# Norm steps spread over more units, and gathered rows turned by a DMA: a change to a two-layer kernel with a mixer, an MLP and 16 routed experts

## The chip, the cores and the metric

The kernel runs on one core of a Trainium2 chip. The metric is the device time of one execution in microseconds; the kernel before takes 1593.85 us (median of 3 runs, 1592.38 to 1593.87). Engines are named as in the profile: PE is TensorE's matmuls and PEld its weight loads, DVE is VectorE, ACT is ScalarE, POOL is GpSimd, SP is SyncE, which here only issues DMAs.

## The reference, cut to what matters

The input is 2048 tokens of width 512. A layer norm and an RMS norm lead into the mixer and the MLP; a second layer norm leads into a mixture of experts in which each token goes to the best 6 of 16, beside one shared expert.

```python
def mixer_and_mlp(x):                       # x: (2048, 512), 4 sequences of 512
    h = rmsnorm(x)
    xp, z = split(h @ W_in.T)               # 1024 + 1024
    x = x + (silu(causal_conv4(xp) + conv_b) * silu(z)) @ W_out.T
    h = rmsnorm(x)
    return x + relu(h @ W_mlp1.T) @ W_mlp2.T          # 2048 hidden

def experts(f):
    probs = softmax(f @ gate_w.T)                      # 16 experts
    idx = top_k(probs + gate_b, 6)
    y = sum over e of probs[e] * ((silu(f@w1[e].T + b1[e]) * (f@w3[e].T + b3[e])) @ w2[e].T + b2[e])
    return y + (silu(f@ws1.T + bs1) * (f@ws3.T + bs3)) @ ws2.T + bs2   # experts 352 wide, shared 704

x = x + mixer_and_mlp(layernorm(x))
x = x + experts(layernorm(x))
```

## The kernel before, in words

Every matmul is done on f16 halves: an f32 operand is split into a high part and the rest (low), and three passes (high by high, high by low, low by high) replace one product. Weights arrive as f32 in `staged`, ACT writes the high half (`split_high`, L932) and DVE the low one (`split_low`, L1133). Weights of the mixer, the MLP and the first shared units stay in SBUF; those of the 16 experts (64 pieces) and of two shared units (4 pieces) are written back to HBM as halves (`e_split`, `s_split`) to be read again later.

The tokens are four blocks (b) of 512. `plan()` writes out one order of steps by hand, and each engine walks through that list and picks its own part. The unit of work is U, an up-projection of one chunk for one block: 24 matmuls of 128x512 (L668), put into one of two slots of the PSUM `ring`. Its down-projection D (L679: 12 matmuls in the mixer and shared phases, 24 in the MLP) adds to `downs` two or three units later. Units 0 to 31 are the mixer (a first group of four chunks for each of the blocks, then a second group), 32 to 63 the MLP, 64 to 79 the first part of the shared expert; the last 8 units come after the routed experts. In the mixer phase a unit asks of ACT two copies out of PSUM and two Silus and a copy (L1044, L1047, L1051, L1069, L1075), and of DVE three convolution steps, a product and a low half (L1199, L1213, L1217).

Between units lie steps: "stats" and "squares" take statistics (DVE, L1141 and L1184) with a square root on ACT right after them (L895); "norm" and "scale" work out scales on DVE and then scale the rows on ACT into `nat` (L906, L1009); T turns `nat` into `xt`, 8 transposes on PE (L711), then a high half on ACT (L1032) and a low half on DVE (L1483), and goes through the same two ring slots as U; "center" writes the layer-normed rows back to `acc`; "final" is the second layer norm of a block, whose rows are stored to `f_rows` in f32; G and P are the gate and the ranks; "places" works out on DVE where each token's row stands in the slot table (L1319, L1321), and "slots" the table of slots (ends with L1389).

The routed experts are 111 slots of 128 token rows. POOL gathers the rows of slot s from `f_rows` by an indirect DMA (L611), PE turns them in four transposes to PSUM (`slot_rows`, L766), ACT and DVE make the halves `xs` (L962, L1394), PE does 24 up matmuls (L777), DVE and ACT the bias, Silu and product (L1404, L967, L1407, L1411), PE turns the product (L786), ACT and DVE halve it (L972, L1416), PE does 9 down matmuls (L796), ACT weights the rows (L979) into one of two buffers of `yout`, and POOL adds them to `sums_at` in HBM by an indirect DMA (L631). A scatter waits for the one before it to have landed, and L979 of a slot waits for the scatter of two slots before, since `yout` has two buffers. PE's order in a slot is:

```python
slot_hidden(s - 1)                 # L786, 3 transposes
slot_up(s, i)                      # L777, 24 matmuls
slot_rows(s + 1, i + 1, landed)    # L766, 4 transposes
slot_down(s - 1, i - 1)            # L796, 9 matmuls
```

ACT's order is the halves of slot s-1, the Silu of s, the rows of s+1, then the weighting of s-1. An expert's halves are loaded into one of three buffers (L492, L493, L499) as soon as the expert three before it is done.

Of the kernel before, what the change touches and what calls it, by code (L numbers as in the profile page):

```python
# [5 lines left out]
F32 = mybir.dt.float32  # L6
# [7 lines left out]
P = 128  # L14
# [3 lines left out]
NB = 4  # L18
# [35 lines left out]
FIRST_PIECE, MIX_PIECES = 8, 24  # L54
# [4 lines left out]
PEELED = 1  # L59
FIRST = 6  # L60
LAG = 5
PAIRS = 8


def plan():
# [19 lines left out]
    before, after = ({n: [] for n in range(ahead + 2)} for _ in range(2))  # L85
# [6 lines left out]
    for b in range(1, NB):  # L92
        after[at[MIX, 0, b, 0] + 1].append(("center", b))
        u = at[MIX, 0, b, 0]
        before[u - 2].append(("T", 0, b, 0))
        before[u - 1].append(("T", 0, b, 1))
    for b in range(NB):
        last = at[MIX, 1, b, 3]
        after[last + 3].append(("squares", 1, b))
        after[last + 3].append(("scale", 1, b))  # L100
        before[last + 5].append(("T", 1, b, 0))
        before[last + 6].append(("T", 1, b, 1))
# [5 lines left out]
        after[last + 6].append(("places", b))  # L108
    after[at[MLP, 1, NB - 1, 3] + 7].append(("slots",))
    for group in range(3):  # L110
        for j in range(4):
            after[16 * group + 3 * j + 3].append(("split", 4 * (group + 1) + j))
# [3 lines left out]
    for p in range(N_PIECES):  # L116
        late = p - MIX_PIECES
        u = FIRST_PIECE + p if late < 0 else at[MLP, 0, 0, 0] + late * 31 // (N_PIECES - MIX_PIECES)
# [14 lines left out]
    steps = [("stats", 0), ("norm", 0), ("split", 0), ("T", 0, 0, 0), ("T", 0, 0, 1), ("consts", 0), ("split", 1)]  # L133
# [7 lines left out]
    steps += down(ahead - 2) + [("RT", 0)] + down(ahead - 1) + [("RU", 0), ("RT", 1)]  # L141
# [11 lines left out]
def layer(nc, x, w_mix, w_mlp, w_shared, w_moe, b_moe, conv, gate_w, gate_b, out_bias, out):  # L153
# [27 lines left out]
    f_rows = nc.dram_tensor("f_rows", [T + P, D], F32, kind="Internal").ap()  # L181
# [7 lines left out]
    with ExitStack() as ctx:  # L189
# [71 lines left out]
        xs = moe[:, 0:4 * D].rearrange("p (i a n) -> p i a n", i=2, a=2)  # L261
        hid = moe[:, 4 * D:4 * D + 4 * HP].rearrange("p (i a n) -> p i a n", i=2, a=2)
        ga = moe[:, 4 * D + 4 * HP:4 * D + 4 * HP + 2 * HE].bitcast(F32)
        un = h32[:, 0:HP]
        xrow, yout = rows[:, 0, 0:2], rows[:, 0, 2:4]
# [12 lines left out]
        rows_loaded = [sem(f"rows_loaded{i}") for i in range(2)]  # L278
# [16 lines left out]
        r_xt = sem("r_xt")  # L295
        r_xhi = sem("r_xhi")
        r_xs = sem("r_xs")
# [23 lines left out]
        final_ready = sem("final_ready")  # L321
        gate_high = sem("gate_high")
# [83 lines left out]
        def _(sp):  # L406
# [44 lines left out]
            def store_f(b):  # L451
                sp.wait_ge(final_ready, b + 1)
                sp.dma_start(f_rows[b * TB:(b + 1) * TB, :].rearrange("(t p) d -> p t d", p=P), nat
                             ).then_inc(stored, 16)

            def clear_sums():
# [5 lines left out]
                sp.dma_start(f_rows[T:T + P, :], zeros[:, 0:D]).then_inc(zeroed, 16)  # L462
# [53 lines left out]
            for step in steps:  # L516
# [15 lines left out]
                elif kind == "slots":  # L532
# [29 lines left out]
        def _(pool):  # L562
# [32 lines left out]
            pool.wait_ge(filled, 2 * t_item(2, NB - 1, 1) + 2)  # L595
            pool.wait_ge(stored, 16 * NB)
# [5 lines left out]
            def gather(s, i, free):  # L602

                column = pool.value_load(slot_row[0:1, bass.ds(s * TABLE, 1)], min_val=0, max_val=COLUMNS - 1)
                if free is not None:
                    pool.wait_ge(r_xt, free)
# [5 lines left out]
                    xrow[:, i % 2, :], None, f_rows,  # L612
# [1010 lines left out]
```

## Time and profile before

| | us |
|---|---|
| median of 3 runs | 1593.85 (1592.38 to 1593.87) |
| the profiled execution, its own time | 1596.95 |
| its span in the profile | 1595.3 |
| PE busy | 1516.4 (95%) |
| DVE busy | 816.4 (51%) |
| ACT busy | 595.9 (37%) |
| POOL busy | 413.8 (26%) |

A row of the timeline gives start, duration, engine, line, operation, output and input, how many instructions, and in brackets how long the engine had been idle before and what ended that. In the windows table the columns are each engine's busy time with its instruction count, the granted clock of TensorE (1.00 is the higher of its two levels, 2.4 GHz), the share of the 16 DMA engines' time in use, and GB/s. "To landing" is the time from the start of the issuing instruction to the arrival of the transfer.

### The profile page before, as it was taken

What the parts mean: (1) busy time and instruction counts of PE and PEld (TensorE: products, weight loads), DVE (VectorE), ACT (ScalarE), POOL (GpSimd) and SP (SyncE); (2) the same over time, 40 slices, a digit from 0 to 9 for tenths busy, and PEclk for the clock granted to TensorE, in tenths of its full rate; (3) what the DMA queues carried; (4) which work ended last, traced back from release to release, by engine and by line L of the source; (5) the groups of instructions that cost most, each with busy time, mean ns of one, the idle gap of its engine ahead of it and who ended that gap; (6) DMA issues with size and microseconds to landing.
All of it is one profiled execution on the core that took longest, in us unless ns stands there. A gap on an engine that the chain in (4) does not pass through costs nothing.

```text
span 1595.3 us, 26790 instructions
## 1 busy us (share of the span) xinstructions
PE 1516.4 (95%) x8356; PEld 825.5 (52%) x8357; DVE 816.4 (51%) x1534; ACT 595.9 (37%) x898; POOL 413.8 (26%) x446
## 2 busy tenths in 40 slices
PE   4999988999999999998999999899889999999998
PEld 2444434444444444443456666566556666666653
DVE  6677677755443566666244444344334444444435
ACT  4676566643222443331133333233223333333321
POOL 0000000000000006547024444344434444444410
PEclk8999999999999999998999999999999999999999
DMA  6115444458654554102255645786964664444444
GB/s 208 41 53 175 173 153 142 154 202 311 221 182 159 200 173 150 48 28 77 75 158 85 147 85 85 196 209 147 283 179 83 133 162 85 81 85 84 79 86 158
DMA packets 84389, 220.79 MB, mean 138 GB/s; under 512 B 11893, under 2 KB 12917, under 8 KB 83305
## 3 DMA queue, kind: packets, MB, share of 16 engines
q1 hardware_dynamic: 56232, 161.15, 29.5%
q0 software_dynamic: 28096, 58.84, 20.4%
q8 instruction: 37, 0.61, 0.2%
q14 instruction: 24, 0.19, 0.0%
HBM read 140.16 MB, written 79.79 MB: 138 GB/s over the span
## 4 chain that ended last, share of the span: by engine, by line
PE 78%; DMA 9%; DVE 7%; ACT 4%; issue 2%; POOLq 1%; POOL 0%; DVEq 0%; ACTq 0%
PE ring L668 24%; PE ring L777 20%; PE downs L679 16%; PE downs L796 11%; DMA sums_at<-rows,pair_now 8%; PE ring L766 2%; PE ring L786 2%; PE ring L711 1%; DVE stats L1141 1%; DVE tmp L1199 1%; ACT rows L906 1%; DVE acc L1520 1%; PE ring L688 0%; DVE weights L1133 0%; ACT weights L932 0%
## 5 line engine op out<-in xcount | busy, mean ns | idle before, releaser
L668 PE MATMUL ring<-xt,weights 128*128 128x512 f16 x2016 | 464.1, 388 | 18.7 <-DVE tmp L1199 15.8
L777 PE MATMUL ring<-weights,moe 128*128 x2664 | 416.3, 313 | 1.7 <-POOLq L621 1.1
L668 PEld LDWEIGHTS ring<-xt,weights 128*128 128x128 f16 x2016 | 199.9, 100 | 263.3 <-issue 20.4
L777 PEld LDWEIGHTS ring<-weights,moe 128*128 128x128 f16 x2664 | 260.1, 98 | 131.1 <-issue 3.8
L679 PE MATMUL downs<-weights,hidden 128*128 128x512 f16 x1392 | 313.8, 379 | 0.9 <-DVE acc L1520 0.9
L590 POOL DMA_INDIRECT place_at<-pair_i,table_i x96 | 97.6, 1016 | 614.9 <-DVE table_i L1330 586.8
L796 PE MATMUL downs<-weights,moe 128*128 x999 | 237.0, 383 | 16.7 <-DVE moe L1416 16.7
L679 PEld LDWEIGHTS downs<-weights,hidden 128*128 128x128 f16 x1392 | 136.0, 98 | 165.5 <-issue 1.7
L631 POOL DMA_INDIRECT sums_at<-rows,pair_now x111 | 177.5, 1599 | 146.9 <-ACT rows L979 110.8
L1416 DVE TENSOR_TENSOR moe<-ring,moe 128x384 f16<-128x384 f32 x111 | 61.9, 558 | 246.1 <-ACT moe L972 246.1
L796 PEld LDWEIGHTS downs<-weights,moe 128*128 128x128 f16 x999 | 98.4, 99 | 113.2 <-issue 21.9
L979 ACT ACTIVATE rows<-downs,pair_now 128x512 f32<-128x512 f32 x111 | 76.3, 687 | 209.2 <-PE downs L796 109.9
L611 POOL DMA_INDIRECT rows<-f_rows,pair_now x111 | 114.7, 1034 | 90.1 <-POOL pair_now L607 86.0
L967 ACT ACTIVATE moe<-moe 128x352 f32<-128x352 f32 x111 | 55.1, 496 | 192.6 <-DVE moe L1404 192.6
L1407 DVE SCALAR_TENSOR_TENSOR h<-ring,staged 128x352 f32<-128x352 f32 x111 | 58.1, 523 | 107.0 <-PE ring L777 106.9
L1199 DVE SCALAR_TENSOR_TENSOR tmp<-xpad,convp,tmp 128x512 f32<-128x512 f32 x96 | 72.1, 751 | 53.8 <-ACT tmp L1047 42.8
L962 ACT ACTIVATE moe<-ring 128x512 f16<-128x512 f32 x111 | 66.0, 594 | 87.8 <-PE ring L766 87.7
L1496 DVE SCALAR_TENSOR_TENSOR hidden<-ring,hidden 128x1024 f16<-128x1024 f32 x32 | 39.1, 1222 | 115.8 <-ACT hidden L1056 115.8
L1133 DVE SCALAR_TENSOR_TENSOR moe<-staged,moe 128x1088 f16<-128x1088 f32 (+1 forms) x68 | 85.6, 1267 | 23.9 <-ACT moe L932 22.3
L1404 DVE SCALAR_TENSOR_TENSOR moe<-ring,staged 128x352 f32<-128x352 f32 x111 | 58.2, 525 | 62.0 <-PE ring L777 52.4
L1056 ACT ACTIVATE hidden<-ring 128x1024 f16<-128x1024 f32 x32 | 32.7, 1021 | 148.2 <-PE ring L668 148.2
L932 ACT ACTIVATE moe<-staged 128x1088 f16<-128x1088 f32 (+1 forms) x68 | 73.2, 1087 | 27.1 <-DMA staged<-w_moe 22.0
(187 smaller groups left out, 1160.4 us busy)
## 6 DMA issues: line engine op xcount, KB each, us to landing
staged<-w_moe SPq DMA_DIRECT2D x64, 544.0 KB, 4.8
e_split<-moe SPq DMA_DIRECT2D x64, 544.0 KB, 3.4
weights<-e_split SPq DMA_DIRECT2D x16, 1408.0 KB, 7.5
weights<-e_split SPq DMA_DIRECT2D x16, 768.0 KB, 6.8
staged<-w_mlp SPq DMA_DIRECT2D x8, 1024.0 KB, 6.0
staged<-w_mix SPq DMA_DIRECT2D x8, 768.0 KB, 5.3
staged<-b_moe SPq DMA_DIRECT2D x16, 352.0 KB, 8.3
rows<-x SPq DMA_DIRECT2D x4, 1024.0 KB, 7.6
```

The source lines that it names most:

```text
L590: pool.indirect_dma_start(place_at, bass.IndirectOffsetOnAxis(ap=table_i[:, b, t, k:k + 1].bitcast(U32), axis=0), pair_i[:, b, t, k, :], N ...
L611: pool.indirect_dma_start(xrow[:, i % 2, :], None, f_rows, bass.IndirectOffsetOnAxis(ap=pair_now[:, i % PAIRS, 0:1].bitcast(U32), axis=0)) ...
L631: pool.indirect_dma_start(sums_at, bass.IndirectOffsetOnAxis(ap=pair_now[:, i % PAIRS, 0:1].bitcast(U32), axis=0), yout[:, i % 2, :], None ...
L668: mm = pe.matmul(ring[:, 2 * slot + m, :], w_of(pw, w0, P), rows_t(px, k), start=(k == 0 and n == 0), stop=(k == KD - 1 and n == 2))
L679: mm = pe.matmul(downs[:, t, :], hidden[:, hslot, ph, c, t * P:(t + 1) * P], w_of(pw, UP + c * D, D), start=(first and c == 0 and n == 0), ...
L777: mm = pe.matmul(ring[:, m, 0:HE], xs[:, i % 2, px, k * P:(k + 1) * P], expert(j, (2 * k + m) * HE, HE, pw), start=(k == 0 and n == 0), st ...
L796: mm = pe.matmul(downs[:, i % 2, :], hid[:, i % 2, ph, c * P:(c + 1) * P], expert(j, EUP + c * D, D, pw), start=(c == 0 and n == 0), stop= ...
L932: act.activation(dst, staged[:, i % 2, 0:cols], ACT.Copy, scale=WS).then_inc(w_high, 1)
L962: act.activation(xs[:, i % 2, 0, :], ring[:, 2, :], ACT.Copy).then_inc(r_xhi, 1)
L979: act.activation(yout[:, i % 2, :], downs[:, i % 2, :], ACT.Copy, scale=pair_now[:, i % PAIRS, 1:2].bitcast(F32)).then_inc(r_y, 1)
L1133: dve.scalar_tensor_tensor(out=low, in0=staged[:, i % 2, 0:cols], scalar=WS, in1=high, op0=ALU.mult, op1=ALU.subtract).then_inc(w_ready, 1)
L1199: ins = dve.scalar_tensor_tensor(out=tmp[:, u % 2, :], in0=xpad[:, u % 2, tap:tap + TB], scalar=convp[:, cc, tap:tap + 1], in1=tmp[:, u % ...
```

## The change

- The norm steps come in four parts placed at different units: statistics, the square root on ACT (a step "root" before the next unit), the scales on DVE (in the middle of a unit), and the scaling of rows on ACT (step "nat"). T steps of the first two norms go ahead of the downs that are due at a unit, one or more units later than before. "center" moves from one unit behind a block's first unit to four.
- "places" becomes three steps behind successive units, "slots" two.
- The 12 weight splits for the mixer's second group and the MLP that were at every third unit go to a list of units. Of the 68 pieces, 12 instead of 24 are split in the mixer phase, at listed units, and 56 instead of 44 in the 31 units from 32 on.
- `f_rows` holds each row as an f16 high half and an f16 low half (the same 2 KB). "final" gets two more operations over a block, a copy to f16 on ACT and a subtraction on DVE, each 128x2048, and the store waits for the second.
- In the slots, the four transposes on PE and the two halving operations of ACT and DVE go. Instead ACT issues one DMA that turns the 128x1024 f16 row buffer into eight 128x128 blocks, two slots ahead; there are four buffers for the gathered rows and four for the turned ones, and a gather waits for the turn four slots before it instead of for PE's transposes.

```diff
-    after[0] += [("stats", 1), ("split", 2)]
-    after[1] += [("norm", 1), ("split", 3), ("consts", 1)]
-    after[2].append(("center", 0))
+    after[0] += [("split", 2), ("stats", 1)]
+    before[1].append(("root", 2))
+    mid[1] += [("norm", 1), ("split", 3)]
+    mid[2].append(("nat", 0, 1))
+    after[5].append(("consts", 1))
     for b in range(2, NB):
-        after[at[MIX, 0, b, 0] - 5].append(("stats", b))
-        after[at[MIX, 0, b, 0] - 4].append(("norm", b))
+        u = at[MIX, 0, b, 0] - 3
+        after[u - 1].append(("stats", b))
+        before[u].append(("root", 2))
+        mid[u].append(("norm", b))
+        after[u].append(("nat", 0, b))
...
     for b in range(NB):
-        last = at[MIX, 1, b, 3]
-        after[last + 3].append(("squares", 1, b))
-        after[last + 3].append(("scale", 1, b))
-        before[last + 5].append(("T", 1, b, 0))
-        before[last + 6].append(("T", 1, b, 1))
+        u = at[MIX, 1, b, 3] + 5
+        after[u].append(("squares", 1, b))
+        before[u + 1].append(("root", 1))
+        mid[u + 1].append(("scale", 1, b))
+        after[u + 1].append(("nat", 1, b))
+        first[u + 3].append(("T", 1, b, 0))
+        first[u + 4].append(("T", 1, b, 1))
...
-        after[last + 6].append(("places", b))
-    after[at[MLP, 1, NB - 1, 3] + 7].append(("slots",))
+        for part in range(3):
+            after[last + 6 + part].append(("places", b, part))
+    for part in range(2):
+        after[at[MLP, 1, NB - 1, 3] + 9 + part].append(("slots", part))
+    for w, u in enumerate((7, 11, 13, 15, 19, 21, 25, 29, 35, 38, 41, 44)):
+        after[u].append(("split", 4 + w))
...
-        steps += due[n] + before[n] + [("U", n, inside.get(n) if n >= mixed else None)]
+        steps += first[n] + due[n] + before[n] + [("U", n, inside.get(n) if n >= mixed else None)] + mid[n]
...
-            def slot_rows(s, i):
-
-                act.wait_ge(r_xt, s + 1)
-                act.activation(xs[:, i % 2, 0, :], ring[:, 2, :], ACT.Copy).then_inc(r_xhi, 1)
+            def turn_rows(s, i, landed, free):
+
+                act.wait_ge(rows_loaded[i % TURNS], landed)
+                if free is not None:
+                    act.wait_ge(r_up, free)
+                act.sem_inc(turning, 1)
+                act.dma_start_transpose(xs[:, i % TURNS], xrow[:, i % TURNS, :]).then_inc(x_turned[i % TURNS], 16)
...
                         centered(acc[:, b], nat, small[:, 4, :], small[:, 5, :]).then_inc(final_ready, 1)
+                        act.wait_ge(final_ready, b + 1)
+                        act.activation(frow[:, :, 0, :], nat, ACT.Copy).then_inc(f_high, 1)
...
                         center()
+                        dve.wait_ge(f_high, step[1] + 1)
+                        dve.tensor_tensor(frow[:, :, 1, :], nat, frow[:, :, 0, :], ALU.subtract).then_inc(f_low, 1)
...
-            def slot(s, i, landed):
+            def slot(s, i, turned):
 
                 slot_hidden(s - 1)
-                slot_up(s, i)
-                if landed is not None:
-                    slot_rows(s + 1, i + 1, landed)
+                slot_up(s, i, turned)
                 slot_down(s - 1, i - 1)
```

## Rows read from the trace of the kernel before

**Rows 1.** The chain that ended last, shares of the span by engine.

```profile
PE 78%; DMA 9%; DVE 7%; ACT 4%; issue 2%; POOLq 1%; POOL 0%; DVEq 0%; ACTq 0%
```

**Rows 2.** Timeline of PE from the first unit on.

```profile
16.12 13.05 PE L668 MATMUL ring<-xt,weights 128*128 128x512 f16 x48 [0.71 <-DVE xt L1483]
40.51 1.94 PE L711 MATMUL ring<-ident,rows 128*128 128x128 f32 x8 [11.34 <-ACT rows L906]
...
129.31 5.35 PE L668 MATMUL ring<-xt,weights 128*128 128x512 f16 x24 [1.14 <-DVE tmp L1199]
```

**Rows 3.** The chain over the mixer's last units: start, us, what.

```profile
299.90 2.59 PE downs L679 x12
...
323.27 0.87 PE ring L711 x8
...
331.92 5.18 PE ring L668 x24
```

**Rows 4.** Timeline around a "squares" and "scale" step, units 22 to 24.

```profile
229.81 1.90 ACT L932 ACTIVATE weights<-staged 128x2048 f16<-128x2048 f32 x1
...
236.33 7.01 PE L668 MATMUL ring<-xt,weights 128*128 128x512 f16 x24 [4.96 <-DVE tmp L1199]
```

**Rows 5.** Timeline behind two "final" steps, blocks 0 and 3.

```profile
544.31 1.22 DVE L1496 SCALAR_TENSOR_TENSOR hidden<-ring,hidden 128x1024 f16<-128x1024 f32 x1 [3.90 <-ACT hidden L1056]
...
546.75 5.34 PE L668 MATMUL ring<-xt,weights 128*128 128x512 f16 x24
...
685.41 5.35 PE L668 MATMUL ring<-xt,weights 128*128 128x512 f16 x24 [1.52 <-DVE tmp L1227]
```

**Rows 6.** Timeline of PE behind "slots".

```profile
742.55 0.61 PE L696 MATMUL downs<-weights,hidden 128*128 128x512 f16 x1 [5.05 <-DVE hidden L1243]
```

**Rows 7.** Timeline of POOL between the table and the slots.

```profile
800.96 0.18 POOL L607 COPY pair_now<-rows 128x2 int32 x1 [29.91 <-PE ring L766]
```

**Rows 8.** The chain in the slots: first up, one slot, the end.

```profile
804.38 3.58 PE ring L777 x24
...
1401.33 3.58 PE ring L777 x24
1404.91 0.44 PE ring L766 x4
...
1407.62 3.58 PE ring L777 x24
...
1526.63 5.18 PE ring L668 x24
```

**Rows 9.** Windows table, a quiet stretch of the slots (8 slots).

```profile
1350.00:1400.00 50.00, 50.00 (x321) 32.27 (x320) 21.57 (x41) 17.29 (x32) 22.30 (x24) 1.00 0.46 84
```

**Rows 10.** Scatter (L631), slots between 1300 and 1400 us.

```profile
DMA to landing us min/median/max: 4.5/4.8/4.9
```

**Rows 11.** The chain where scatters end last, three of them.

```profile
1052.40 4.92 DMA sums_at<-rows,pair_now
...
1058.12 4.73 DMA sums_at<-rows,pair_now
...
1116.69 7.34 DMA sums_at<-rows,pair_now
```

**Rows 12.** DMA issues: output and input, queue, count, KB each, us to landing.

```profile
weights<-e_split SPq DMA_DIRECT2D x16, 1408.0 KB, 7.5
...
f_rows<-rows SPq DMA_DIRECT2D x4, 1024.0 KB, 4.3
...
slot_dram<-slot_i SPq DMA_DIRECT2D x1, 2.5 KB, 1.7
```

**Rows 13.** Timeline of ACT in one slot.

```profile
1403.90 0.50 ACT L967 ACTIVATE moe<-moe 128x352 f32<-128x352 f32 x1 [1.78 <-DVE moe L1404]
...
1407.41 0.69 ACT L979 ACTIVATE rows<-downs,pair_now 128x512 f32<-128x512 f32 x1 [1.42 <-PE downs L796]
```

**Rows 14.** Timeline of SP, the issue of one load.

```profile
1265.61 0.54 SPq L492 DMA_DIRECT2D weights<-e_split  x1
```

More of the change, by code:

```diff
@@ L58 @@
 TABLE = 5
-PEELED = 1
-FIRST = 6
+PEELED = 2
+FIRST = 13
 LAG = 5
 PAIRS = 8
+TURNS = 4
+TURNED_AHEAD = 2
 def plan():
@@ L116, in plan @@
     for p in range(N_PIECES):
-        late = p - MIX_PIECES
-        u = FIRST_PIECE + p if late < 0 else at[MLP, 0, 0, 0] + late * 31 // (N_PIECES - MIX_PIECES)
+        late = p - len(MIX_PIECES)
+        u = MIX_PIECES[p] if late < 0 else at[MLP, 0, 0, 0] + late * 31 // (N_PIECES - len(MIX_PIECES))
         if u in inside:
@@ L131, in plan @@
         due[u + (3 if u <= mixed else 2)] += down(u)
-    steps = [("stats", 0), ("norm", 0), ("split", 0), ("T", 0, 0, 0), ("T", 0, 0, 1), ("consts", 0), ("split", 1)]
+    steps = [("stats", 0), ("root", 2), ("norm", 0), ("split", 0), ("T", 0, 0, 0), ("T", 0, 0, 1), ("consts", 0), ("split", 1)]
     for n in range(ahead):
@@ L140, in plan @@
         steps += after[n]
-    steps += down(ahead - 2) + [("RT", 0)] + down(ahead - 1) + [("RU", 0), ("RT", 1)]
+    steps += down(ahead - 2) + down(ahead - 1) + [("RU", 0)]
     tail = [("RH", N_SLOTS - 1), ("U", ahead, None), ("RD", N_SLOTS - 1), ("U", ahead + 1, None)]
@@ L277, in layer @@
         w_loaded = [sem(f"w_loaded{i}") for i in range(2)]
-        rows_loaded = [sem(f"rows_loaded{i}") for i in range(2)]
+        rows_loaded = [sem(f"rows_loaded{i}") for i in range(TURNS)]
+        x_turned = [sem(f"x_turned{i}") for i in range(TURNS)]
+        turning = sem("turning")
         sums_loaded = [sem(f"sums_loaded{i}") for i in range(2)]
@@ L531, in _ @@
                     store_f(step[1])
-                elif kind == "slots":
+                elif kind == "slots" and step[1]:
                     load_table()
@@ L980, in slot_sums, with slot @@
                                scale=pair_now[:, i % PAIRS, 1:2].bitcast(F32)).then_inc(r_y, 1)
-            def slot(s, i, free):
+            def slot(s, i, free, t=None):
                 slot_hidden(s - 1, i - 1)
                 slot_silu(s)
-                if not isinstance(s, int) or s + 1 < N_SLOTS:
-                    slot_rows(s + 1, i + 1)
+                ahead, j = s + TURNED_AHEAD, i + TURNED_AHEAD
+                if not isinstance(s, int):
+                    turn_rows(ahead, j, t * (PAIRS * 16 // TURNS) + 16 * (j // TURNS + 1), s + (TURNED_AHEAD - TURNS + 1))
+                elif ahead < N_SLOTS:
+                    one_turn(ahead)
                 slot_sums(s - 1, i - 1, free)
@@ L995, in walk @@
                         split_high(step[1])
-                    elif kind == "stats":
-                        root(2)
-                    elif kind == "squares":
-                        root()
-                    elif kind == "norm" and step[1]:
-                        b = step[1]
-                        nat_free(0, b)
-                        scales_here()
-                        centered(acc[:, b], nat, norms[:, b, 2, :], norms[:, b, 3, :]).then_inc(nat_ready, 1)
-                    elif kind == "scale":
-                        b = step[2]
-                        scales_here()
-                        for t in range(NT):
-                            ins = act.activation(nat[:, t, :], acc[:, b, t, :], ACT.Copy, scale=small[:, 5, t:t + 1])
-                        ins.then_inc(nat_ready, 1)
+                    elif kind == "root":
+                        root(step[1])
+                    elif kind == "nat":
+                        _, n, b = step
+                        nat_free(n, b)
+                        scales_here()
+                        if n == 0:
+                            centered(acc[:, b], nat, norms[:, b, 2, :], norms[:, b, 3, :]).then_inc(nat_ready, 1)
+                        else:
+                            for t in range(NT):
+                                ins = act.activation(nat[:, t, :], acc[:, b, t, :], ACT.Copy,
+                                                     scale=small[:, 5, t:t + 1])
+                            ins.then_inc(nat_ready, 1)
                     elif kind == "center":
```

152 lines of the change are left out of this document (71 added, 81 removed).

## The prediction

> **What bounds the kernel now.** I read the chain that ended last first: PE holds 78% of the span, DMA 9%, DVE and ACT 11% together [rows 1]. The kernel is bound by PE with two kinds of holes: places in the first 340 us and around 540 to 750 us where PE waits for ACT and DVE, and places in the slots where the chain runs through scatters. So a DVE or ACT operation that goes is worth something only where it stands in a hole, while a PE instruction that goes counts wherever PE is the chain. I then read the timeline for the first units, the chain for the rest, and the windows and landings for the slots.
>
> **Head: norms in four steps, splits moved.** At the full clock a unit is 5.18 us of ups and, in the mixer, 2.59 us of downs, and a T step is 0.87 [rows 3]. From 16.12 to 129.31 PE does 11 ups, 9 downs and 6 T: 11 x 5.18 + 9 x 2.59 + 6 x 0.87 = 85.5 us of a stretch of 113.2, so 27.7 are lost [rows 2]. Some 17 of these lie at the start: the clock is still low (13.05 instead of 10.36 for two ups), PE idles 11.34 before the first T of block 1, and what follows runs slow. The other 10.7 come later. From 129.31 to 331.92 come 23 ups, 23 downs and 6 T, 178.7 + 5.2 = 183.9 us of 202.6: 18.7 lost [rows 2, 3]. That loss is three copies of one pattern: ACT stands in its queue waiting for the statistics, then scales rows and splits weights (1.90 us), and only then comes to the next unit; PE waits 4.96 us and the next ups take 7.01 instead of 5.18 at a lowered clock [rows 4].
>
> The new order puts the square root, the DVE scales and the row scaling behind different units. No work is taken out but 12 pieces, and each unit then has at most some 3 us more than its own on ACT, against the 7.77 of PE. I take five sixths of 10.7 + 18.7, 24 us. At the very start T of block 1 now stands behind the third unit, so PE does three units and then waits; ACT reaches the rows of block 1 only after the evacuation of that unit, about 44 us. The fourth unit then starts about 48 instead of 52, worth 3 us. Head: -27. From both sides: 0 if each wait only moves to another place, -45 if all of what is lost in both stretches goes.
>
> **More pieces in the MLP.** 56 instead of 44 pieces in 31 units. PE is fully busy there, and ACT and DVE have more than half their time free, which covers 12 copies and 12 subtractions. What is not covered is the load of a piece: where it is late, ACT stands in front of the next unit. I take +3, with 0 and +12 as bounds (12 pieces, 1 us each).
>
> **"final" grows.** ACT's copy of 128x2048 to f16 costs 1.90, as the split of that size [rows 4]; DVE's subtraction about twice the 1.22 of 1024 columns, 2.4 [rows 5]. Both stand in the queues in front of the hidden halves of the unit after. For block 0 the DVE half would end at 545.5 + 1.9 + 1.5 = 548.9 (the subtraction ends 2.4 after the copy, in which ACT does its next high half), and PE, which starts its ups at 546.75 without a wait, would start 2.1 later; in block 3 PE waits 1.52 already [rows 5], and all of ACT's 1.9 comes on top. Four blocks at 2 to 3.5 us: +10. Lower bound 0, if the units behind have slack; upper bound 4 x 4.3 = +17.
>
> **"places" and "slots" in parts.** Behind "slots" PE waits 5.05 us, and the downs then run slowly: 0.61 a matmul instead of 0.32, about 3 us more over the group [rows 6]. In two parts each is shorter than a unit's 7.77. Gain 8; bounds 0 and -12. The last "places" ends two units later, up to 15 us; POOL stands idle 29.91 us between its first gathers and the slots, so this is covered [rows 7]. If that cover were gone, each us would delay the first slot. The first turn is issued by ACT behind the last half unit and PE waits for its landing; some +2.
>
> **The slots.** From 804.38 to 1526.63 are 722.3 us for 111 slots; a quiet slot is 1407.62 - 1401.33 = 6.29, of which 0.44 is the four transposes that go [rows 8]. 111 x 6.29 = 698, so some 24 us are lost where expert loads run. I count about 147 us of stretches in which scatters, not PE, are the chain; the other 575 us are 91 quiet slots. If PE stays the bound there, they save 91 x 0.44 = 40.
>
> Three things can take that back. ACT's issue comes first: the turn stands between the Silu (ends 1404.40) and the weighting (starts 1407.41) [rows 13], a hole of 3.0 us, 2.5 in a slot of 5.85. Behind it the next halves have about 2 us of slack before PE's downs need them. So an issue below about 4.3 us costs PE nothing. An issue by SP takes 0.54 [rows 14]; if the eight blocks cost that each, it is 4.3. I take 2, and nothing on the path; the bounds are 0.54 and 4.3. Landing is covered too: two slots ahead is over 9 us, and the gather is up to four slots ahead.
>
> The second is the scatter. Its landing takes 4.8 us [rows 10], and when scatters are the chain the next one starts 5.72 after (1058.12 - 1052.40), 0.8 beyond the landing of 4.92 [rows 11]. So the scatters allow one slot per 4.8 + 0.8 = 5.6 us, and PE will want one per 5.85: 0.25 of slack is left of today's 0.69. The DMA engines are 46% busy in quiet slots [rows 9], and the turn adds 256 KB to the same engines. A load of 1408 KB (to landing 7.5) stretches a scatter to 7.34, by 2.5 us [rows 11, 12]. By bytes 256 KB stretch it by 0.46; if they cost what a gather or scatter of 256 KB costs (0.46 x 6.29 / 2 = 1.45 us of all engines) and half of it hits the scatter, as 2.5 of about 5 does, 0.7. I take 0.5. Then a slot takes 5.6 + 0.5 = 6.1, not 5.85, and the quiet slots save 91 x 0.19 = 17 of the 40.
>
> The third is the stretches where the engines are full: 256 KB more for each of about 20 slots. A store of 1024 KB lands in 4.3, so 256 KB are at most 1.1 us [rows 12]; at 0.6 each, +12. Slots: -5; bounds -40 and +25 as long as the turn is no dearer than a gather.
>
> A quiet slot has 46% of the engines' time in use [rows 9], and a store moves 1024 KB in 4.3 us [rows 12]. The Trainium skill (DMA: Bandwidth & Descriptors, the table with the effective bandwidth of a transposing DMA) gives 261 GB/s, so the turn would be about 1.0 us of the engines, an estimate from that page; the trace has no such DMA. By it the sum would come out as above.
>
> **Sum** against the span of 1595.3: -27 + 3 + 10 - 8 + 2 - 5 = -25, so 1570. The profiled execution's own time (1596.95) is 1.65 above its span and 3.1 above the median of 1593.85, so -25 on the median is 1569. Each unit that is delayed is followed by a stretch at a lower clock, which I have priced only in the head; for that I add 2 and say 1571.
>
> **Rivals.** *The turn is free* (B): the scatter's landing stays under 5.05, PE is the bound at 5.85. For it: the engines are half idle. The slots save 38, the sum is -58 and the time 1536. *The turn stretches the scatters beyond 0.69 us* (C): then a quiet slot is longer than today's 6.29 whatever PE saves, by 1 us for each us of stretch. For it: the turn is issued in the stretch in which the scatter is in flight. At 1.3 us of stretch it is 91 x 0.6 = +55 and some +12 in full stretches, against -20 elsewhere: 1641. The time passes that of before from a stretch of about 0.8 (91 x 0.1 + 12 = 21). *The turn is slow itself* (D): if the eight blocks go one behind another, each at least the 1.7 us in which the smallest DMA lands [rows 12], a slot is 13.6 us; from 5.85 on every us costs 111. At 10 us per slot that is 111 x 3.7 = +410, against -20 elsewhere 1984. Against it: no reason in the trace that blocks of one DMA should not overlap. The Trainium skill (VectorE: DVE Perf Modes, The three transpose paths) prices one 128x128 block by DMA at 1309 ns and says to use TensorE where PSUM will do; eight would be 10.5 us, an estimate from that page. The trace can't decide between the two pages. *The waits of the head only move* (E): the head gives 5 and the rest is as above: -5 + 3 + 10 - 8 + 2 - 5 = -3, 1591.
>
> **How the numbers follow.** A (the sum) 0.46, B 0.15, C 0.18, D 0.10, E 0.11. Within 0.2% of before, 3.2 us, is what a measurement of this kernel can hardly tell from no change. Faster: A 0.43, B 0.15, E 0.06, 0.64; within: A 0.01, C 0.01, E 0.03, 0.05; slower: C 0.17, D 0.10, A 0.02, E 0.02, 0.31. A alone reaches from 1550 to 1592. The range reaches into B and C, 1528 to 1650, and leaves out D and the ends of B and C.
>
> **What the profile after would show.** Head: PE's 32nd mixer unit some 25 us earlier, no row of 5 us before L1199. "final": PE waits of 2 to 4 us behind the ups after it, four times. Slots: the period of L777 in a quiet stretch, 5.85 (B), 6.1 (A), over 6.29 (C), near 10 (D); the landing of the scatter 5.3 in A and over 5.5 in C; the DMA share above 0.6. What would make me wrong: an ACT issue of over 4.3 us, a turn that holds up the other queues for longer than its bytes, or a late first turn.

## The result, and the profile after

The changed kernel takes 1633.53 us (median of 4 runs, 1621.23 to 1651.9) against 1593.12 (1589.29 to 1593.87) for the kernel before in the same session: ratio 1.0229, 95% interval 1.0189 to 1.0268. Ratios here and below leave out slow executions, over 1.5% above the fastest of the same kernel: here 1651.9 us, which is the profiled one. The forecast was 1571 and faster; it is 2.3% slower. The profile has a span of 1650.2 us (the other three are 1619.6, 1627.9 and 1635.8), so its slots are at the long end, and what is read from it is held against the profile of the turn alone (span 1620.8) below.

The first thing to read is the chain that ended last, by engine and by line.

```profile
PE 45%; DMA 33%; DVE 10%; ACT 6%; issue 4%; POOLq 1%; SPq 0%; DVEq 0%; ACTq 0%
DMA sums_at<-rows,pair_now 26%; PE ring L683 18%; PE downs L694 10%; PE ring L785 9%; PE downs L804 5%; DMA staged<-w_moe 3%; DMA moe<-rows 3%; DVE moe L1145 2%; DVE acc L1529 1%; ACT rows L908 1%; PE ring L726 1%; DVE stats L1153 1%; PE ring L794 1%; ACT moe L934 1%; DMA staged<-w_shared 1%
```

PE held 78% of it before [rows 1]; now it is 45%, and the scatters alone hold 26%. The DMA queues of the whole run follow (packets, MB, share of the 16 engines' span), first before, then after. `q1` carries what SP issues, among it the weight loads, and is the same in both; `q0` carries gathers and scatters; `q10` is ACT's queue and carries the turns.

```profile
q1 hardware_dynamic: 56232, 161.15, 29.5%
q0 software_dynamic: 28096, 58.84, 20.4%
```

```profile
q0 software_dynamic: 28096, 58.84, 22.3%
q10 hardware_dynamic: 117216, 29.11, 13.9%
```

A turn is 117216 / 111 = 1056 packets of 248 B on average, and takes 0.139 x 1650.2 / 111 = 2.07 us of all 16 engines, where my bound was the 1.45 of a gather. That is a mean over two quite different numbers. First a quiet stretch, one without weight loads, 1500 to 1550 us, queues and landings, and the windows of two more quiet stretches (columns as in [rows 9]):

```profile
q0 software_dynamic: 1841, 4.36, 58.1%
q10 hardware_dynamic: 8784, 2.18, 30.2%
...
sums_at<-rows,pair_now POOLq DMA_INDIRECT x9, 4.7
```

```profile
850.00:900.00 50.00, 50.00 (x310) 30.79 (x309) 17.75 (x35) 13.57 (x26) 24.80 (x27) 1.00 0.80 136
950.00:1000.00 50.00, 50.00 (x309) 30.54 (x308) 18.33 (x35) 13.57 (x26) 23.45 (x25) 1.00 0.74 138
```

Then the stretch of 1000 to 1200 us, in which most experts are loaded:

```profile
q1 hardware_dynamic: 5604, 21.24, 38.7%
q0 software_dynamic: 4698, 10.98, 33.7%
q10 hardware_dynamic: 23107, 5.75, 29.8%
...
staged<-b_moe SPq DMA_DIRECT2D x9, 352.0 KB, 17.7
sums_at<-rows,pair_now POOLq DMA_INDIRECT x22, 7.1
```

```profile
1050.00:1100.00 50.00, 37.05 (x224) 22.10 (x223) 12.66 (x24) 9.38 (x18) 14.63 (x15) 0.92 1.00 210
1150.00:1200.00 50.00, 35.73 (x179) 19.49 (x177) 10.44 (x20) 7.82 (x15) 14.62 (x15) 0.83 1.12 187
```

Where nothing is loaded, a turn takes 0.302 x 50 / 8.32 = 1.8 us of the engines between 1500 and 1550 us and 1.5 between 850 and 900 (9056 packets, 26.0%), PE is busy for 49 to 50 of 50 us and the scatter lands in 4.7 to 4.9 as before [rows 10]. Beside the loads it takes 0.298 x 200 / 21.9 = 2.7 us; the engines' share reaches 1.00 and more (over 1.00 the packets' times overlap), PE is busy for 36 to 37 of 50 us, and its clock falls to 0.83. In these 200 us the kernel before does 29 scatters and this one 22; the turn alone does 23, with 2.6 us of the engines for a turn (24288 packets, 29.4%), so this is not peculiar to the slowest execution. The chain there is made of scatters:

```profile
1077.16 7.00 DMA sums_at<-rows,pair_now
...
1084.97 16.75 DMA sums_at<-rows,pair_now
...
1137.25 15.65 DMA sums_at<-rows,pair_now
...
1162.64 16.58 DMA sums_at<-rows,pair_now
```

In the kernel before, the chain of the same 200 us has scatters of 4.7 to 10.9 us, so [rows 11] doesn't show the longest:

```profile
1162.86 10.94 DMA sums_at<-rows,pair_now
```

What ACT waits for over the slots (total, times, longest) shows the same, first before, then after:

```profile
ACT rows L979 <- DMA sums_at<-rows,pair_now: 99.3, 33, 8.1
```

```profile
ACT rows L988 <- DMA sums_at<-rows,pair_now: 277.1, 67, 14.5
```

And PE's waits over the whole run, after:

```profile
PE ring L785 <- DMA moe<-rows: 68.9, 13, 10.2
PE downs L804 <- DVE staged L1425: 23.0, 19, 3.8
PE ring L726 <- DVE place L1318: 16.2, 3, 7.9
PE ring L726 <- DVE rows L1186: 11.6, 1, 11.6
```

The first is a turn that lands late (54.6 us in 9 waits in the turn alone), the third is new and lies behind "final".

The spans split at five landmarks: the start of the first 48 downs of the MLP, the gates of blocks 0 and 3, the first up of slot 0, the end of the slots. Every kernel has 68.8 to 68.9 us behind the slots. The last column is the slots' length less 111 periods of PE's own, 6.29 us where PE turns the rows and 5.85 where it doesn't: the time that the slots take beyond PE.

| profiled run | MLP's downs | gate 0 | gate 3 | slots begin | slots' length | beyond PE |
|---|---|---|---|---|---|---|
| before (span 1595.3) | 337.1 | 568.4 | 701.3 | 804.2 | 722.2 | 24.0 |
| after (1650.2) | 323.8 | 568.0 | 715.7 | 809.6 | 771.8 | 122.5 |
| schedule alone (1578.4) | 320.7 | 563.5 | 696.2 | 790.1 | 719.5 | 21.3 |
| turn alone (1620.8) | 336.2 | 569.5 | 713.1 | 816.5 | 735.5 | 86.2 |
| ranks first (1628.1) | 322.3 | 567.5 | 714.9 | 808.9 | 750.4 | 101.1 |
| 24 pieces early (1605.8) | 321.2 | 556.2 | 697.8 | 791.7 | 745.2 | 95.9 |
| half turn (1609.8) | 324.2 | 568.2 | 715.9 | 809.9 | 731.1 | 81.8 |
| before, light loads (1567.9) | 334.9 | 566.1 | 699.2 | 802.2 | 696.9 | -1.3 |
| after, light loads (1544.5) | 324.1 | 568.8 | 716.7 | 810.7 | 665.0 | 15.7 |
| schedule, 24 pieces (1569.7) | 321.2 | 554.3 | 686.4 | 780.4 | 720.5 | 22.3 |
| before, idle turn (1660.9) | 335.3 | 566.5 | 700.6 | 804.1 | 788.0 | 89.8 |
| before, idle copy (1599.6) | 334.7 | 566.0 | 699.0 | 802.0 | 728.8 | 30.6 |
| before, idle pieces (1594.2) | 336.0 | 567.2 | 701.8 | 803.9 | 721.5 | 23.3 |

So the 55 us of the profiled pair are -13.3 in the mixer, +12.9 in the MLP until gate 0, +14.8 between the gates, -9.0 until the slots, and +49.6 in the slots. The slots of the four profiles with whole turns and full loads run from 735.5 to 771.8; only the 49.6 of the slowest is that large.

### The profile page after: what moved, and what is told of

Its sections match the earlier page's. It is cut to its first block, busy times and chain, and to the rows that moved or that the text cites. A ratio compares the mean times of both kernels' runs of the same rounds, so it can differ in the third digit from the quotient of the medians.

```text
span 1650.2 us, 25840 instructions
## 1 busy us (share of the span) xinstructions
PE 1486.5 (90%) x7912; PEld 778.2 (47%) x7913; DVE 757.9 (46%) x1427; ACT 536.9 (33%) x789; POOL 418.3 (25%) x446
## 3 DMA queue, kind: packets, MB, share of 16 engines
q0 software_dynamic: 28096, 58.84, 22.3%
q10 hardware_dynamic: 117216, 29.11, 13.9%
## 4 chain that ended last, share of the span: by engine, by line
PE 45%; DMA 33%; DVE 10%; ACT 6%; issue 4%; POOLq 1%; SPq 0%; DVEq 0%; ACTq 0%
DMA sums_at<-rows,pair_now 26%; PE ring L683 18%; PE downs L694 10%; PE ring L785 9%; PE downs L804 5%; DMA staged<-w_moe 3%; DMA moe<-rows 3%; DVE moe L1145 2%; DVE acc L1529 1%; ACT rows L908 1%; PE ring L726 1%; DVE stats L1153 1%; PE ring L794 1%; ACT moe L934 1%; DMA staged<-w_shared 1%
## 5 line engine op out<-in xcount | busy, mean ns | idle before, releaser
L785 PE MATMUL ring<-weights,moe 128*128 x2664 | 435.3, 322 | 69.1 <-DMA moe<-rows 68.9
L683 PE MATMUL ring<-xt,weights 128*128 128x512 f16 x2016 | 456.6, 384 | 11.2 <-DVE xt L1492 5.6
L785 PEld LDWEIGHTS ring<-weights,moe 128*128 128x128 f16 x2664 | 266.5, 100 | 211.3 <-issue 72.5
L683 PEld LDWEIGHTS ring<-xt,weights 128*128 128x128 f16 x2016 | 197.8, 99 | 253.2 <-issue 10.1
L804 PE MATMUL downs<-weights,staged 128*128 x999 | 236.3, 382 | 23.1 <-DVE staged L1425 23.0
L1425 DVE TENSOR_TENSOR staged<-ring,staged 128x384 f16<-128x384 f32 x111 | 61.9, 557 | 376.5 <-ACT staged L981 376.5
L804 PEld LDWEIGHTS downs<-weights,staged 128*128 128x128 f16 x999 | 97.8, 98 | 131.6 <-issue 33.3
L976 ACT ACTIVATE staged<-staged 128x352 f32<-128x352 f32 x111 | 55.1, 496 | 212.3 <-DVE staged L1413 212.3
L1413 DVE SCALAR_TENSOR_TENSOR staged<-ring,staged 128x352 f32<-128x352 f32 x111 | 58.2, 524 | 80.4 <-PE ring L785 52.9
L622 POOL COPY pair_now<-rows 128x2 int32 x111 | 82.5, 743 | 13.8 <-issue 8.3
L726 PE MATMUL ring<-ident,rows 128*128 128x128 f32 x192 | 30.6, 314 | 44.8 <-DVE place L1318 16.2
```

The lines of the kernel that those rows point to most:

```text
L622: pool.tensor_copy(pair_now[:, i % PAIRS:i % PAIRS + 1, :], tokens[:, bass.ds(column, 1), :]).then_inc(pair_ready, 1)
L683: mm = pe.matmul(ring[:, 2 * slot + m, :], w_of(pw, w0, P), rows_t(px, k), start=(k == 0 and n == 0), stop=(k == KD - 1 and n == 2))
L785: mm = pe.matmul(ring[:, m, 0:HE], xs[:, i % TURNS, px * KD + k, :], expert(j, (2 * k + m) * HE, HE, pw), start=(k == 0 and n == 0), stop= ...
L804: mm = pe.matmul(downs[:, i % 2, :], hid[:, i % 2, ph, c * P:(c + 1) * P], expert(j, EUP + c * D, D, pw), start=(c == 0 and n == 0), stop= ...
```

## The experiments

**The schedule alone.** The plan's new order and the steps in parts, with the slots and `f_rows` of the kernel before.

```diff
 # the hunks of plan(), "root", "nat", "places" and "slots" in parts: as in the change
-            act.dma_start_transpose(xs[:, i % TURNS], xrow[:, i % TURNS, :]).then_inc(x_turned[i % TURNS], 16)
+            act.activation(xs[:, i % 2, 0, :], ring[:, 2, :], ACT.Copy).then_inc(r_xhi, 1)
```

> The schedule of the change (norm steps, placement and slot table in parts, pieces and splits moved) on the slots of before: PE turns the gathered rows, f_rows in f32, final as before. Theory S (the turning DMA, at 2.07 us of all 16 engines for each slot, is what makes the change slower, and the schedule is a gain): about 1575 us, mixer phase 15 us shorter, the MLP phase no more than 10 us longer, slots at 722 us as before. Theory M (the MLP phase gives the schedule's gain back whatever the slots do): 1590 to 1600 us, with the gate of the first block at the time of before, 568 us.

Measured: 1580.5 us (1576.38 to 1588.43), ratio 0.9918 [0.9892, 0.9943]. This fits theory S, though the MLP grew by more than its 10 us and the time lies 5 us above its 1575. The order is a gain: -16.4 in the mixer, +11.5 in the MLP, nothing between the gates, -9.0 before the slots, -2.7 in them.

**The turn alone.** The plan of the kernel before, with the halves in `f_rows` and the turned rows.

```diff
-    after[0] += [("split", 2), ("stats", 1)]      # and the rest of the new plan
+    after[0] += [("stats", 1), ("split", 2)]
```

> The turned rows alone on the schedule of before: f16 rows, the two operations added to final, the turning DMA, no transposes of rows on PE. Theory S: 1593 + 19 to 50 for the slots + 15 for final = 1625 to 1650 us, with scatter landings of 6 us and more over most of the slots. Theory M: the slots are near 722 us and the whole is within 10 us of before.

Measured: 1625.78 us (1621.46 to 1664.02), ratio 1.0195 [1.0161, 1.0229], at the lower end of theory S. The loss is the turn's: +10.7 between the gates, from the two operations of "final", and +13.3 in the slots of the profiled run. Together the two parts would make 0.9918 x 1.0195 = 1.011; the change makes 1.023. By the landmarks some 7 us of what is missing lie before the slots, and the rest in the slots, whose length varies by up to 36 us between the four profiles with whole turns. What decides it within this spread isn't shown; one execution of the turn alone took 1664.02.

**Ranks before "final".** In the kernel after, DVE stands at its subtraction for ACT's copy while the ranks P of the block before are queued behind, and T's ring slot behind these. The rows of ACT, DVE and PE:

```profile
589.77 1.91 ACT L1034 ACTIVATE rows<-rows 128x2048 f16<-128x2048 f32 x1
...
591.71 2.29 DVE L1476 TENSOR_TENSOR rows<-rows 128x2048 f16<-128x2048 f32 x1 [5.02 <-ACT rows L1034]
...
594.26 0.21 DVE L1318 TENSOR_TENSOR place<-ring,first_place 128x64 f32<-128x64 f32 x1
...
594.52 1.97 PE L726 MATMUL ring<-ident,rows 128*128 128x128 f32 x8 [4.08 <-DVE place L1318]
```

```diff
-        before[last + 2].insert(0, ("final", b))
+        before[last + 2].append(("final", b))
```

> The changed kernel with the ranks of the block before (P) put ahead of final in the order, so that DVE empties the ring slot of P before it waits for ACT's f16 copy. If the waits of PE's T step on the ranks (4.1, 7.9, 4.2 us in the profile after) come from that order: they go, and the time falls by 12 to 18 us from the changed kernel's, to about 1615 us. If only the length of final counts (rival): PE waits as long on the hidden halves instead, and the fall is under 5 us.

Measured: 1625.28 us (1614.82 to 1629.79), ratio 1.0173 [1.0133, 1.0214]; gate 0 to gate 3 takes 147.3, as before the edit. PE's waits between 540 and 780 us:

```profile
PE ring L683 <- DVE hidden L1505: 9.0, 3, 3.8
PE ring L683 <- DVE tmp L1239: 3.8, 1, 3.8
PE ring L726 <- ACT rows L908: 3.5, 1, 3.5
```

The 16.2 us for the ranks are gone and others stand in their place: PE waits 16.3 us in all here, against 19.4 before the edit. So the rival is borne out, that the length of "final" in both queues counts and not which step is queued behind it.

**24 pieces early.** The kernel after with 24 of the 68 pieces split in the mixer phase instead of 12.

```diff
+MIX_PIECES = tuple(range(8, 32))
```

> The changed kernel with 24 pieces split in the mixer phase, one in each of units 8 to 31, as before, and 44 in the MLP phase. If the 12 moved pieces cost the MLP phase more than they give the mixer: PE's wait of 5.8 us at 388 us goes, the gate of the first block comes at or before 560 us, and the time falls by 3 to 10 us. If the move is right (rival): the mixer phase gets 10 us longer and the time rises.

Measured: 1607.82 us (1586.36 to 1623.05, 10 runs), ratio 1.0044 [1.0011, 1.0076]. From the mixer's end to gate 0 takes 235.0 instead of 244.2, and the mixer is no longer (321.2 against 323.8). Moving 12 pieces out of the mixer phase gave nothing there and cost 9 us in the MLP. The time fell by more than the 3 to 10 us expected, from a ratio of 1.0229 to 1.0044; beyond the 9 us that is shorter slots in the profile (745.2 against 771.8), within the spread above and not shown to come from the pieces.

**Half a turn.** Only the high half of the rows is turned, and PE uses it in place of the low half too, so the low half of the gathered rows is left out of the result.

```diff
-                act.dma_start_transpose(xs[:, i % TURNS], xrow[:, i % TURNS, :])
+                act.dma_start_transpose(xs[:, i % TURNS, 0:KD], xrow[:, i % TURNS, 0:D])
```

> The changed kernel in which the DMA turns only the high half (128x512, 128 KB) and PE uses it in place of the low half too: the same matmuls, waits and issues, half the turned bytes; the low half of the gathered rows is left out of the result. Theory S (the engines' time of the turn is the price; 2.07 us of all 16 engines a slot becomes 1.04): the slots, 741 to 772 us in the changed kernel, fall to 690 to 710 us, below the 722 of before. Rival L (a turn costs by being there: its latency, its flush or its order on ACT's queue): the slots stay within 10 us of 741 to 772.

Measured: 1600.72 us (1592.15 to 1611.53, 10 runs), ratio 1.0041 [1.0019, 1.0064]; the slots take 731.1. That lies between the two expectations and decides neither: half the packets (60384) take 5.1% of the engines, 0.74 us a turn. The profile is the slowest of the ten; its slots are 40.7 us shorter than in the profile after, but only 4.4 shorter than in the turn alone. From 1318 to 1535 us, nearly without loads, its slots take 6.19 us on average, held by scatters (4.7 to 6.3 us each in the chain between 1395 and 1432), though the engines' share is lower than in the kernel after. PE has holes there:

```profile
1400.00:1450.00 50.00, 47.61 (x288) 28.15 (x287) 16.49 (x32) 12.51 (x24) 23.66 (x24) 1.00 0.65 104
```

**Light loads, before and after.** From the fourth expert on, 7/8 of an expert's weights aren't loaded, so later experts compute in part with what an earlier one left in the buffer.

```diff
+            up_cols = EUP if j < 3 else EUP // 8
+            end_col = ECOLS if j < 3 else EUP + (ECOLS - EUP) // 8
```

> The kernel of before in which from the fourth expert on only an eighth of the columns of the expert's weights is loaded; the rest is left out, so later experts compute with what is in the buffer. A kernel bound by PE in the slots keeps 111 x 6.29 = 698 us: 24 us less than its 722.

> The changed kernel with the same seven eighths of the expert loads from the fourth on left out. Theory S (it loses where turns, gathers, scatters and loads together want more than the engines have): the slots come down from 741 to 772 to 650 to 665 us, close to 111 x 5.85 = 649, and below e6 by 35 us or more. Rival Q (the turn slows the scatters in quiet stretches too): a slot stays at 6.1 us or more, 677 us or more.

Measured: before with light loads 1569.6 us (1569.22 to 1570.85), ratio 0.9857 [0.9834, 0.9879]; after with light loads 1547.2 (1544.52 to 1551.03), ratio 0.9719 [0.9691, 0.9747]. With light loads the turn is a gain: the slots take 665.0 against 696.9, 31.9 less where 35 or more were expected. A window of each, before first:

```profile
1300.00:1350.00 50.00, 50.00 (x320) 32.24 (x318) 21.56 (x40) 17.28 (x32) 22.12 (x25) 1.00 0.45 82
```

```profile
1300.00:1350.00 50.00, 49.88 (x309) 30.50 (x307) 17.58 (x34) 13.31 (x26) 24.27 (x26) 1.00 0.92 132
```

The turn doubles the engines' share, to 0.92, and PE has next to no hole. So here the turn beside gathers and scatters costs next to nothing, 16 us beyond PE over all slots; the large loss needs the loads. The half turn shows that some 12 us (35 periods of 6.19 instead of 5.85) can be lost nearly without them.

**The schedule with 24 pieces.** The two good parts together, with no turn.

```diff
+MIX_PIECES = tuple(range(8, 32))    # in the kernel of the schedule alone
```

> The schedule of the change on the slots of before, with 24 pieces in the mixer phase as before. From the phases of the runs so far: mixer 16 us shorter than before, the gate of the first block at 552 to 558 us (568 before, 564 with the moved pieces), placement 9 us shorter, the slots as before: 1565 to 1572 us, faster than before by 1.3 to 1.8%. If the piece list is no cause (rival): 1580 us, as the schedule alone.

Measured: 1571.28 us (1570.45 to 1572.99), ratio 0.9867 [0.9844, 0.989]. It beats both kernels.

**An idle turn in the kernel before.** PE keeps its transposes; ACT issues a turn of the same size from constant data, which nobody reads.

```diff
+                if free is not None:
+                    act.wait_ge(idle_turned[i % 2], free)
+                act.sem_inc(turning, 1)
+                act.dma_start_transpose(idle[:, i % 2], xt[:, 0, 0, 0:2, :]).then_inc(idle_turned[i % 2], 16)
```

> The kernel before, in which ACT issues from slot 1 on one turn of 256 KB a slot out of a constant part of xt into two spare buffers; nobody reads them, PE keeps its four transposes and its period of 6.29. So the turn costs engine time and gives nothing. Theory S (the price is the time of the 16 DMA engines, which the expert loads, gathers and scatters need too): the turn takes 2.0 to 2.1 us of all 16 engines each; the quiet slots stay within 0.1 of 6.29 at a DMA share of 0.75 to 0.85, the stretches with loads grow, and the slots take 735 to 765 us against 722.2 before; the time is 1605 to 1635. Theory L (the price is that PE waits for turns that land late): nobody waits here, so the slots take 720 to 727 and the time is within 0.4% of the kernel before, 1588 to 1600.

Measured: 1661.16 us (1654.04 to 1663.28), ratio 1.0405 [1.0382, 1.0428]; the slots take 788.0, +65.8. Theory L is out as the whole price: PE waits for no turn here. Theory S has the place right and the size too small: it had 735 to 765 for the slots, with 2.0 to 2.1 us of the engines for a turn, where 1.92 are measured. ACT's waits over the slots, and the longest scatter of the chain:

```profile
ACT rows L982 <- DMA sums_at<-rows,pair_now: 179.5, 38, 16.8
...
1334.15 19.62 DMA sums_at<-rows,pair_now
```

Quiet slots stay at 6.29, and nearly the whole price lies beside the loads, as scatters of up to 19.6 us. With it the turn's account comes out nearly: +65.8 for the turn and 111 x 0.44 = 49 saved on PE make +17, and the turn alone measured +13.3. Beyond PE that is 24.0 in the kernel before, 89.8 with the idle turn and 86.2 with the turn alone. This accounts for one profile of the turn alone, not for the 122.5 of the profile after.

**An idle plain copy of the same bytes**, and **the same copy into pieces of 256 B**.

```diff
-                act.dma_start_transpose(idle[:, i % 2], xt[:, 0, 0, 0:2, :])
+                act.dma_start(idle[:, i % 2], xt[:, 0, 0, 0:2, :].rearrange("p k t -> p (k t)").rearrange("p (c n) -> p c n", c=2 * KD))
```

```diff
-...bitcast(F16).rearrange("p (i c n) -> p i c n", i=2, c=2 * KD)
+...bitcast(F16).rearrange("p (c i n) -> p i c n", i=2, c=2 * KD)
```

> As the run before it, with a plain copy of the same 256 KB between the same two buffers in place of the turn, rows of 2 KB. Theory S in its form 'the price lies in the small packets': the copy takes 0.7 to 1.5 us of all 16 engines (a gather of the same size takes about 1.45 by the kernel before), and the slots take 722 to 738, at most half of what the idle turn adds. The rival 'any 256 KB more cost this much': the copy takes as much engine time as the turn, some 2 us, and the slots grow by as much as with the turn, to within 5 us.

> The kernel before with the idle plain copy of 256 KB a slot, whose destination now lies in pieces of 256 B (the two spare buffers are interleaved block by block), so that it goes in about as many and as small packets as the turn, but turns nothing. Theory N (the turn's price is the number of its packets, 1056 a turn at some 30 ns of one engine each): the copy takes 1.6 to 2.2 us of all 16 engines and the slots come out within 20 us of the idle turn's 788. Theory X (the price lies in the turning): the copy takes 0.6 to 1.2 us, and the slots take 725 to 745, near the plain copy's 728.8. If it shows well under 1000 packets a copy, the run doesn't decide.

Measured: the copy 1601.94 us (1598.78 to 1604.58), ratio 1.0052 [1.0036, 1.0067], slots 728.8; the copy in pieces 1594.01 (1591.69 to 1595.87), ratio 1.0008 [0.9999, 1.0018], slots 721.5. The queue that carries them over the whole run, for the turn, the copy and the copy in pieces:

```profile
q10 hardware_dynamic: 116160, 28.85, 12.7%
```

```profile
q10 hardware_dynamic: 15840, 28.84, 4.9%
```

```profile
q10 hardware_dynamic: 114400, 28.84, 8.0%
```

Per slot that is 1.92, 0.71 and 1.16 us of the 16 engines. The pieces are nearly as many packets as the turn's (1040 against 1056) and cost no time that can be told from none; their slots come out even below theory X's 725. So the number and the size of the packets aren't the price. What is left is that the transfer turns, with the longer hold of its issue on ACT. Between 1000 and 1200 us, beside the loads, the same queue in the idle turn and the pieces:

```profile
q10 hardware_dynamic: 23370, 5.80, 31.8%
```

```profile
q10 hardware_dynamic: 29120, 7.34, 16.6%
```

A turn there is 0.318 x 200 / 22.1 = 2.9 us of the engines, against 0.219 x 50 / 8 = 1.4 in a quiet stretch of the same run (1500 to 1550 us); a copy in pieces is 1.2 in both.

```profile
q10 hardware_dynamic: 8448, 2.10, 21.9%
```

Yet engine time isn't the whole of it either. The half turn takes 0.74 us of the engines, as much as the plain copy's 0.71, and its slots take 81.8 us beyond PE where those with the plain copy take 30.6. The two stand in different kernels, with PE's period at 5.85 and 6.29, so this is a hint and no proof.

The plain copy's own 6.6 us may in part be ACT's wait for the copy before it (33.9 us in 9 waits), which the idle turn doesn't show. What the copies don't match is how long ACT is held by the issue (ns, shortest, median, longest), first the idle turn, then the plain copy:

```profile
L994 ACTq DMA_TRANSPOSE staged<-xt x110: 1247/1249/8603, 814.3 to 1589.0; - x110
```

```profile
L994 ACTq DMA_DIRECT2D staged<-xt x110: 472/472/525, 812.2 to 1527.8; - x110
```

Three of the turn's issues are 6.8 to 8.6 us long, the others at most 2.6. All three end before the scatter then in flight lands (1098.44 against 1099.36, 1046.13 against 1047.61, 1343.11 against 1353.77), and ACT's weighting waits for that scatter; so the long issues aren't what the chain waits for there.

## Why the prediction was wrong

**The head, -27: right in kind, half in size.** Unit 34 starts at 316.59 instead of 331.92 [rows 3], -15.3. The first stretch ends at 121.10 instead of 129.31 [rows 2], -8.2, and the second gives 7.1 more, where the two together were to give 27. The row of 5 us before the convolution is gone, as predicted, but others came. PE's waits in the second stretch:

```profile
PE downs L694 <- DVE acc L1529: 5.1, 2, 2.5
PE ring L683 <- DVE tmp L1211: 2.6, 2, 1.3
PE ring L683 <- DVE xt L1492: 2.4, 1, 2.4
```

They are 10.1 us where the kernel before had 13.1. The step that failed here is "five sixths of what is lost": about half came back, and half of the waits that are left stand at the downs instead of the ups.

**The pieces, +3: it is 9 to 10, inside the bounds.** Until gate 0 the MLP takes 244.2 instead of 231.3; with 24 pieces early the same plan takes 235.0 with the turn and 233.1 without. One wait of it shows in a row of PE's T steps of that phase; with 24 early the longest wait there (380 to 400 us) is 0.72:

```profile
388.41 1.97 PE L726 MATMUL ring<-ident,rows 128*128 128x128 f32 x8 [5.75 <-DVE xt L1492]
```

The "more than half of their time free" was an average; it didn't cover the 12 pieces.

**"final", +10: right.** It is +10.7 with the old plan and +14.8 in the new one, inside the 0 to 17. The two operations last 1.91 and 2.29, near the 1.90 and 2.4 of the prediction. What I named as queued behind them, the hidden halves, was second: the ranks came first. Moving the ranks showed that either costs about the same.

**"places" and "slots", -8: right** (-9.0, with no wait of PE over 0.21 us between 725 and 765 us, where there was one of 5.05 [rows 6]). **The first turn, +2:** nothing; the way from gate 3 to the first slot is 93.9 with it and 93.95 without.

**The slots, -5: wrong, and here the sign was lost.** Four steps of it can be told apart. The issue by ACT was to be harmless below 4.3 us, and is; its row (duration ns min, median, max):

```profile
L967 ACTq DMA_TRANSPOSE moe<-rows x111: 1247/1290/2059, 805.0 to 1566.7; - x111
```

The quiet slots were to take 6.1, held by a stretched scatter. Most take 5.85, as rival B had it, though the half turn shows the predicted mechanism at work (6.19). The chain over two of them after the change:

```profile
1564.02 3.58 PE ring L785 x24
1567.60 1.94 PE downs L804 x9
1569.54 0.33 PE ring L794 x3
1569.87 3.58 PE ring L785 x24
```

"Landing is covered too" failed beside the loads: PE waits 68.9 us in 13 waits for turns that land late. The idle turn, for which PE never waits, costs as much, so that wait isn't needed for the loss.

The step that turned the sign is the stretches where the engines are full: "256 KB are at most 1.1 us; at 0.6 each, +12" for about 20 slots. I priced the turn by its bytes from a store, and set the condition that it is no dearer than a gather (1.45 us). I also took 7.34 us for what a load makes of a scatter, where the kernel before has up to 10.94. Beside the loads a turn takes 2.7 to 2.9 us, the scatter and gather beside it slow down too, and where there was +12 the runs have +66 (the idle turn) and +62 beyond PE (the turn alone). A gain of 49 on PE can't pay for that. Rival C had nearly the right time (1641), by quiet slots over 6.29 us, which no run shows; its nearness is chance. Rival D was refuted by the period of 5.85. The Trainium skill (VectorE: DVE Perf Modes, The three transpose paths) has 1309 ns a block. Eight added up would be 10.5 us, an estimate from that page; the trace contradicts it, for with light loads a turn lands 3.3 to 6.0 us after its issue begins (medians of four windows without loads). The Trainium skill (VectorE: DVE Perf Modes, Rules for kernel authors) advises TensorE where PSUM will do, and that comes out right here. The Trainium skill (DMA: Bandwidth & Descriptors, Latency and other measured facts) has 261 GB/s for a turning DMA, which makes 1.0 us of a turn, an estimate from that page; measured are 1.4 in a quiet stretch of the idle turn and 2.9 beside loads.

Left open: why a turn and a load in flight together cost each other more than their packets. The idle copies exclude bytes and packets; that it isn't the longer hold on ACT is read from the chain at three places, not from a run of its own. What in the turning holds the engines, and why half a turn costs more than a plain copy of the same engine time, isn't shown. That the loads make the difference is shown for the size of a load, not for its source (HBM) or its queue. Nor is it shown what makes the slots of the other three profiles with whole turns 10 to 36 us longer than those of the turn alone.

## What to carry to other kernels

A transfer is priced with its own kind, in the stretch where the engines are fullest, not by its bytes in a quiet one: the same turn was nearly free at a DMA share of 0.9 without weight loads and cost 66 us beside them. Engine time alone doesn't give the price: 1.16 us of a copy in pieces cost nothing, while half a turn, at 0.74 us, came with slots within 5 us of those of the turn alone (one profile of each). An idle transfer of the doubtful kind, added to the kernel before, measures the price by itself before anything is rebuilt around it. Spreading norm steps over units was worth keeping, and so is splitting 24 pieces early: 1571.3 us, 1.3% less than the kernel before.

## What the runs showed of the hardware

- A turn of 128x1024 f16 within SBUF is 1056 packets of 248 B on average. In stretches without weight loads it takes 1.4 us of the 16 engines in the kernel with the idle turn and 1.4 to 2.2 in the others with whole turns; beside weight loads 2.6 to 2.9. A plain copy of the same bytes is 0.70 to 0.73 in both, and in 1040 packets of 252 B 1.2 in both. The Trainium skill (Advanced Engine Details and Errata, X-Bar Transpose (TRN2)) calls a turning DMA as fast as a regular one. Here it takes 2.7 times the engine time (1.92 against 0.71), 2.0 times in a quiet stretch (1.4 against 0.70).
- 1040 packets instead of 144 took 1.16 instead of 0.71 us of the engines and no time from the kernel (ratio 1.0008).
- Issued by ACT a turn holds it for 1.25 us and more, up to 2.06 in the changed kernel and three times 6.8 to 8.6 in that with the idle turn; a plain copy holds it for 0.47.
- With the engines' share near or over 1.0, a scatter of 256 KB took up to 19.6 us. In the kernel before its median was 4.8 and its longest 10.9.
